# The first triangle-times-decays product of each lane, moved from four GpSimd steps to one wide VectorE step, with a new order of the two lanes' steps

## What was changed

The product for the first sequence leaves GpSimd's list (two lanes x four instructions of 128x128) and becomes one VectorE instruction of 128x512 per lane, placed between `m_dt` and `m_silu`. The strings of all five engines are new. In the stretch that follows, among others: VectorE of lane 1 does its new step ahead of `m_skip` of lane 0, lane 0's first norm rows go ahead of `m_dtx` of lane 1, and TensorE does `m_gram` and `m_z` of lane 1 after `m_yb1` of lane 0. TensorE's string has 16 constant matmuls ahead of the first `d` where it had 15.

```diff
-                 ... m_dt_done m_decay m_xh m_gram_sb ...
+                 ... m_dt_done m_decay m_rd0 m_xh m_gram_sb ...
...
-    "pool": "m_rstd m_rd0 x_k_r1 x_k_m x_k_l n0_rstd c_mask c_resid n1_rstd f_weighted n2_rstd l_resid "
+    "pool": "m_rstd x_k_r1 x_k_m x_k_l n0_rstd c_mask c_resid n1_rstd f_weighted n2_rstd l_resid "
...
 TURNS = {
-    "sp": "01010101",
+    "sp": "10100101",
     "pe":
-        "0000010ffff1101gg0ggg0101010000bbbbbb0011110011011010ddd1ddddd0ddd0dd1dd011dddddd1dd0d01dd0dd0000100"
-        "10001g000000010100001011111110111110011110101110101ffffffff001011001010ff1010ggggggg0111ffff0111bb10"
-        "1c01001000e10fff0ffff01c0111d110110010001001000000001001100111011101110010001111111011111111",
+        "0000001ffffff1011ggggg00100eeee0000101b011110011011010ddd1ddddd0ddd0dd1dd011dddddd1dd0d01dd0dd000010"
+        "010001h000000010001001011111110111110011110101110101ffffffff001011001010ff1010ggggggg0111ffff0111bb1"
+        "01c01001000e10fff0ffff01c0111d111010010001000100000001001111011101100011101001011111110111111",
     "dve":
-        "0010100001010001010110011011000100101001001001101011011011101011000111000100011010011110001101000011"
-        "011111111100001011001000101011101011011101",
+        "0010100000101000101101100101110001001010010010011010110110111010110001110001000110100111100011010000"
+        "11011111111100001010101010010011110101011101",
     "act":
-        "0000001010101011000101111100110100110001100000101110110010110101100001111111000000000011111111010100"
-        "001101110111",
+        "0000001010011011001001101110110010110001100000101101110001110101100001111111000000000011111111010100"
+        "001110111011",
-    "pool": "010011000010111011000111100101",
+    "pool": "0010001010111011000110101101",
 }
...
+            def m_rd0(g):
+
+                dve.wait_ge(*at(g, "m_decay"))
+                dve.tensor_tensor(decays(g, 0), spread(tri, 1, HS), spread(sm[5][g][:, 0:HS], 2, P), ALU.mult)\
+                   .then_inc(sig("m_rd0", g), 1)
...
-                m_stats, m_norm, m_dt_rows, m_dt_one, m_taps, m_dt, m_silu, m_gram, m_sz, m_dtx,
+                m_stats, m_norm, m_dt_rows, m_dt_one, m_taps, m_dt, m_rd0, m_silu, m_gram, m_sz, m_dtx,
...
-            def m_rd0(g):
-
-                pool.wait_ge(*loaded("shapes"))
-                pool.wait_ge(*at(g, "m_decay"))
-                apart(pool)
-                for h in range(HS):
-                    last = pool.tensor_scalar(decays(g, 0)[:, h, :], tri, sm[5][g][:, h:h + 1], 0.0, ALU.mult, ALU.add)
-                last.then_inc(sig("m_rd0", g), 1)
...
             run("pool", [
-                m_rstd, m_rd0, set_values, x_kparts,
+                m_rstd, set_values, x_kparts,
```

More of the change, by code:

```diff
@@ L95 @@
                  " m_dt_one m_dt_den m_dt_rec"
-                 " m_tap03 m_tap13 m_tap02 m_tap12 m_tap01 m_tap11 m_dt_ratio m_dt_log1p m_dt_done m_decay m_xh m_gram_sb m_sz m_dtx0 m_dtx1 m_mix0 m_mix1"
+                 " m_tap03 m_tap13 m_tap02 m_tap12 m_tap01 m_tap11 m_dt_ratio m_dt_log1p m_dt_done m_decay m_rd0 m_xh m_gram_sb m_sz m_dtx0 m_dtx1 m_mix0 m_mix1"
                  " m_skip0 m_skip1 m_gate",
     "norm_dve": " ".join(f"n{n}_res n{n}_stats0 n{n}_stats1 n{n}_mom n{n}_row0 n{n}_row1" for n in range(6)),
-    "pool": "m_rstd m_rd0 x_k_r1 x_k_m x_k_l n0_rstd c_mask c_resid n1_rstd f_weighted n2_rstd l_resid "
+    "pool": "m_rstd x_k_r1 x_k_m x_k_l n0_rstd c_mask c_resid n1_rstd f_weighted n2_rstd l_resid "
             "n3_rstd x_resid n4_rstd n5_rstd",
```

## What the kernel has to compute

```python
dt = jax.nn.softplus(dt_raw + dt_bias)
dA = jnp.exp(-jnp.exp(A_log) * dt)
dtx = dt[..., None] * xh

def step(h, inp):
    dA_t, dtx_t, B_t, C_t = inp
    h = h * dA_t[:, :, None, None] + dtx_t[..., None] * B_t[:, :, None, :]
    y_t = jnp.einsum('bhpn,bhn->bhp', h, C_t)
    return (h, y_t)
...
x = _layernorm(x + _L0_attn_ref(x, ...), axis=-1)
x = _layernorm(x + _L0_xattn_ref(x, ctx_1024, mask_BxS2_bk0, ...), axis=-1)
x = _layernorm(x + _L0_ffn_ref(x, ...), axis=-1)
...
```

## The kernel as it stood

| | |
|---|---|
| time, median of 3 runs | 146.97 us (146.83 to 147.2) |
| time of the profiled execution | 146.93 us |
| its span on the slowest core | 145.0 us (cores: 144.2 to 145.0) |
| busy PE, share of the span | 134.0 us, 92% |
| busy DVE (VectorE) | 90.9 us, 63% |
| busy ACT (ScalarE) | 70.4 us, 49% |
| busy POOL (GpSimd) | 29.3 us, 20% |
| L1574, `m_rd0`: 8 steps of 128x128 on GpSimd | 4.1 us, mean 529 ns |
| L423, the constant matmuls, 78 of them | 21.2 us busy |
| chain that ended last, by engine | PE 63%, DVE 20%, ACT 8%, issue 4%, POOL 2% |

### One profiled run, no edit

The page is one execution under the profiler, slowest core; times in us unless marked ns, Lnnn a source line. Parts: engine busy times, 40 slices in busy tenths (PEclk is TensorE's granted clock), DMA queues, the critical chain, the costliest instruction groups (busy, mean ns, idle before and its releaser), DMA issues.

```text
span 145.0 us, 3147 instructions; the slowest of 8 cores (144.2 to 145.0 us)
## 1 busy us (share of the span) xinstructions
PE 134.0 (92%) x1215; PEld 93.7 (65%) x1215; DVE 90.9 (63%) x324; ACT 70.4 (49%) x156; POOL 29.3 (20%) x48
## 2 busy tenths in 40 slices
PE   6979999999989999999999999998999999999950
PEld 2466476576445656876776595465546787998950
DVE  1558889849587468344564587994844086443882
ACT  3058979571120793255713445128829873383200
POOL 8310506772311300212001300410001001000011
PEclk9999999999999999999999999999999999999998
DMA  4959999998720000000000000000000000000002
GB/s 111 159 108 362 332 351 309 327 368 247 175 42 5 0 0 0 7 0 5 0 0 5 0 0 5 0 2 5 5 5 5 0 0 0 7 0 0 0 0 72
DMA packets 4758, 10.93 MB, mean 75 GB/s; under 512 B 514, under 2 KB 3528, under 8 KB 4360
## 3 DMA queue, kind: packets, MB, share of 16 engines
q1 hardware_dynamic: 4744, 10.74, 25.1%
HBM read 9.66 MB, written 1.05 MB: 74 GB/s over the span
## 4 chain that ended last, share of the span: by engine, by line
PE 63%; DVE 20%; ACT 8%; issue 4%; POOL 2%; POOLq 1%; DVEq 0%; ACTq 0%
PE bank L851 8%; PE bank L870 6%; PE bank L659 6%; DVE sm L913 5%; PE bank L423 4%; PE bank L411 4%; PE bank L430 4%; PE bank L738 3%; DVE A L974 3%; PE bank L448 3%; PE bank L435 3%; PE bank L630 3%; PE bank L642 2%; POOL sm L1557 2%; ACT L1338 2%
## 5 line engine op out<-in xcount | busy, mean ns | idle before, releaser
L1557 POOL TENSOR_TENSOR sm<-mv,neg_half 128x2 f32<-128x2 f32 x12 | 8.3, 695 | 75.2 <-DVE mv L921 75.2
L423 PE MATMUL bank<-warm 128*128 128x512 bf16 x78 | 21.2, 380 | 0.0
L1517 ACT ACTIVATE HF<-bank,w_shapes 128x256 f32<-128x256 f32 x24 | 9.6, 479 | 8.7 <-PE bank L851 6.9
L913 DVE TENSOR_REDUCE sm<-bank 128x4 f32<-128x512 f32 (+2 forms) x20 | 11.0, 601 | 3.9 <-PE bank L761 2.1
L851 PE MATMUL bank<-T,w_mixture 128*128 128x256 f32 x48 | 12.7, 387 | 0.0
L1353 ACT ACTIVATE A<-bank 128x256 f32<-128x256 f32 (+1 forms) x12 | 4.6, 383 | 15.7 <-PE bank L659 7.5
L1338 ACT ACT_TABLE_LOAD x9 | 11.5, 1283 | 0.9 <-PEq L1683 0.7
L870 PE MATMUL bank<-w_mixture,HF 128*128 128x128 f32 x96 | 11.9, 276 | 0.0
L870 PEld LDWEIGHTS bank<-w_mixture,HF 128*128 128x128 f32 x96 | 11.7, 192 | 0.3
L423 PEld LDWEIGHTS bank<-warm 128*128 128x128 bf16 x78 | 7.4, 100 | 5.5 <-issue 0.4
L1353 ACT ACTIVATE T<-bank 128x256 f32<-128x256 f32 x10 | 3.8, 384 | 14.3 <-PE bank L430 14.3
(11 more groups left out here) (217 smaller groups left out, 268.0 us busy)
## 6 DMA issues: line engine op xcount, KB each, us to landing
w_choice<-in_w_choice SPq DMA_DIRECT2D x1, 2064.0 KB, 13.4
w_choice_down<-in_w_choice_down SPq DMA_DIRECT2D x1, 2048.0 KB, 18.9
w_mixture<-in_w_mixture SPq DMA_DIRECT2D x1, 1552.0 KB, 22.9
KS<-k_parts SPq DMA_DIRECT2D x4, 192.0 KB, 4.3
w_select<-in_w_select SPq DMA_DIRECT2D x1, 672.0 KB, 19.8
k_parts<-KPART SPq DMA_DIRECT2D x4, 128.0 KB, 4.2
w_cross<-in_w_cross SPq DMA_DIRECT2D x1, 384.0 KB, 9.3
X<-in_x SPq DMA_DIRECT2D x2, 128.0 KB, 3.8
```

The source lines that it names most:

```text
L423: mm(bank[g][k][:], dense[:, 0:P], dense, start=True, stop=True)
L913: return dve.tensor_reduce(out_, in_, AX.X, op, negate=negate)
L1517: act.activation(HFW[g][:, e % 4, f * W:(f + 1) * W], bank[g][e % 2][:, f * W:(f + 1) * W], ACT.Gelu, bias=piece["b1"][:, FT1 * e + f:FT1 ...
L1557: pool.tensor_tensor(sm[6][g][:, 0:GB], mv[g][:, :, 1], neg_half[:], ALU.pow)\
```

## Measured

Run time went up by 0.67%.

With the change the kernel takes 148.32 us (148.16 to 148.94, 10 runs). Its ratio to the kernel before is 1.0067 (95% interval 1.0037 to 1.0097), so it is slower by about 0.98 us. The profiled span of the slowest core went from 145.0 to 146.2 us, and the median of either die's cores from 144.6 to 145.7 and 145.6 us. (The median of before that was taken beside these runs, 147.41 us, contains a few disturbed ones; the ratio leaves them out.)

A forecast was written before the change was run, and what follows sets the result against it. In the first 35 us the order of dependent steps was taken to set the time, with VectorE out of room. The terms +0.1 + 0.5 - 0.3 summed to +0.3 us, giving 147.3 us, range 146.3 to 147.9 us.

The forecast's parts named there:

- The removal from GpSimd gives close to nothing: First 35 us, GpSimd: its product steps were not last in lane 0 and ran in shadow in lane 1; gain close to nothing.
- Lane 1's product costs 0.5 us until lane 0's skip: VectorE ahead of lane 0's skip, which had waited only 0.16 us: 0.5 us lost on the way to the first norm.
- Lane 0's product costs 0.1 us: VectorE ahead of the first mix: the 0.59 us wait there takes most of the product up, 0.1 us lost.
- The new order regains 0.3 us: At lane 0's first norm: its rows, ready at 27.91 but started at 28.23 us, no longer wait behind lane 1's steps; 0.3 us regained.
- The sum holds these three terms and no others: Whole kernel: +0.1 + 0.5 - 0.3 = +0.3 us, carried to the end since both lanes are late alike.
- The last block can't win anything back: Last block, 115 to 138 us: TensorE is busy 23.00 of 23.00 us with the same work, so its new order regains nothing.

## Looking back

### Why the prediction was wrong

The main cause of the 0.98 us is that a step which nobody waited for on GpSimd became a step on VectorE, which had no room for it. With all the new orders but the products left on GpSimd the kernel took 147.11 us, ratio 1.0006; with the products on VectorE and the old orders it took 148.55 us, ratio 1.0106. By the intervals in the traces the two products make 0.59 us of the loss directly, ahead of lane 0's skip; 0.14 us comes from the new times of GpSimd's work, and 0.31 us from a gap whose cause isn't known. The order isn't what made it slower; by the same intervals it took back 0.22 us of the loss.

The steps of the prediction, one by one:

- *The removal from GpSimd gives close to nothing.* Right: no interval of the changed kernel is shorter than before. Before the change, lane 0's exponential waited for ScalarE's table load, not for GpSimd.
- *Lane 1's product costs 0.5 us until lane 0's skip, as VectorE had waited only 0.16 us there.* Right: it took 0.69 us, and with the old orders the second product made the skip 0.48 us later than the first alone. With both and the new orders it takes 12.46 us from the first tap to the skip instead of 11.87.
- *Lane 0's product costs 0.1 us, as the 0.59 us that VectorE waited ahead of the first mix takes most of it up.* Right in size, by luck in part: that wait took nothing up. With lane 0's product alone on VectorE and the old orders it was 0.65 us, and the product cost 0.38 us, since a small exponential of lane 1, ahead of lane 0's tanh in ScalarE's list, waited for the late VectorE, and the mix waited for ScalarE. With the new orders the wait is 0.17 us with the product on VectorE or on GpSimd. What makes room is the new order: VectorE waits 0.77 us for that exponential, and the product fell into this wait. That ScalarE's string is the part of the new order that does it is read from the traces; it wasn't changed alone.
- *The new order regains 0.3 us, as lane 0's norm rows go first.* This is the step that failed. The rows did start with less delay than the skip, 0.35 us later than before and not 0.62, but nothing waited for them. On TensorE the transpose that takes them (L430) stands behind lane 0's output product (L535), which waits for lane 0's gate, lane 1's transposes (L490), which wait for lane 1's silu, lane 1's exponent products (L499) and a key product. The chain that ended last, of the changed kernel (start, length, what):

```profile
24.50 0.73 DVE A L1076
25.22 0.04 issue
25.27 1.16 PE bank L535 x8
26.43 0.58 PE bank L490 x4
27.01 1.72 PE bank L499 x4
28.73 0.59 PE bank L435 x2
29.32 0.21 PE bank L548
29.53 0.63 PE bank L549 x2
30.16 0.22 PE bank L430 x2
```

  The rows were done at 29.36 us (28.58 + 0.78), and the transpose (L430) comes at 30.16, after the bias product. Before it was the same: rows done at 28.82 us, transpose on the chain at 29.38 us. With the new orders and the products on GpSimd the rows started 16.90 us after the first tap instead of 17.12, 0.22 us sooner, and the bias product ahead of the transpose still came 0.13 us later. I had looked at how long the rows stood behind VectorE's other work, and not at who waited for them.
- *The sum holds these three terms and no others.* Also wrong. The 0.3 us not regained and two costs left out make up the miss. First, 0.14 us: GpSimd, rid of the products, did its work on lane 0's key parts earlier, at the very time of VectorE's gate and silu, and lane 1's silu took 1.16 us instead of 0.68. With GpSimd's step held until silu was done, silu took 0.68 us and the path was 0.14 us shorter. Second, 0.31 us: the gap in lane 1's top-k, which all runs with both products on VectorE have and the others don't, the one with a single product included; why it comes with them isn't known.
- *The last block can't win anything back.* Right: TensorE is busy 23.00 of 23.00 us there after the change as before, and the interval over it is 74.11 us against 74.10.

The sum as measured is +0.10 + 0.49 + 0.14 + 0.31 + 0.08 for small rest = +1.12 us in the slowest cores' traces, against 0.98 us (0.54 to 1.43 by the interval of the ratio) in the timed runs; the prediction had +0.3. What the new order brings is in these terms already: with the old one the sum of the same intervals is 125.17 us, against 124.95 with the new and 123.83 before. The new order gains 0.27 us ahead of lane 0's skip (12.46 against 12.73 us), where ScalarE's order is what the traces show at work, and loses 0.05 us behind it; the norm rows have no part in it.

On the held-up silu the Trainium skill has a rule, SBUF — State Buffer, section "Who interferes with whom": a VectorE instruction with two inputs in SBUF contends with a GpSimd instruction that reads SBUF. The trace agrees: silu reads two operands from SBUF and was stretched by 0.48 us. The skip, whose third operand, beside one tile and a column in SBUF, comes from PSUM, took 0.86 us beside a GpSimd step that ran from 23.50 to 24.21 us, and 0.87 us where GpSimd was idle (both products moved, old orders). The page's summary for kernel authors adds that the second one to issue waits until the first has finished. That fits the changed kernel: GpSimd's step, 0.67 us by itself, began at 24.75 us under the gate and ended at 25.75, and silu, 0.68 us by itself, ended at 26.30. It doesn't fit the kernel before, where GpSimd's last product step began at 24.02 us, ahead of silu at 24.51, and silu kept its 0.68 us.

### What to carry to other kernels

Before a step is moved off an engine that is idle, ask whether anyone waited for it there: 4.1 us of GpSimd work fell away here and no interval became shorter, while the receiving engine, 7.29 us busy of 8.00, got two steps of 0.69 us and passed on 0.59 us at once. Idle time that an engine shows ahead of a step is room only if what it waits for there doesn't itself wait for that engine: lane 0's 0.59 us took up nothing, as ScalarE came later by as much as VectorE did. A gain from reordering counts only if the consumer of what comes sooner stands ready: look in the chain at what the consumer's engine did before it. And an engine that is relieved does its other work at new times, so ask what that will run beside.

### What the runs showed of the hardware that was not expected

- VectorE and GpSimd held each other up in whole steps: silu 1.16 instead of 0.68 us, GpSimd's subtraction 1.00 or 1.17 instead of 0.67 us, depending on which of its steps met the gate and silu. Before the change it was GpSimd alone that lost. Its products, on no path that mattered, ran beside the same two steps; the last of lane 1's four took 1.32 us where the others took 0.37, and gate and silu took 0.70 and 0.68 us:

```profile
L1574 POOL TENSOR_SCALAR PT<-w_shapes,sm x8: 369/372/1322, 14.7 to 24.0; 128x128 f32<-128x128 f32 x8
```

  What decides which engine gets in first isn't shown.
- Lane 0's two norm rows took 0.78 us where a GpSimd step on a single partition (L1587, 1x256) began 0.05 us after them (at 28.63 us), and 0.59 us before the change, where it had begun 0.24 us ahead of them. The kernels divide the same way: 0.78 us in all with the new order, 0.59 us in all with the old one. This was read from the traces alone, and whether that GpSimd step is the cause wasn't tested.
- A gap of 0.31 to 0.33 us inside one top-k replacement, at the same step on all 8 cores, came with both products on VectorE, in the old order and in the new one, and stayed when GpSimd's step was held and when eight empty instructions were put ahead. It isn't there with one product on VectorE, with the order alone, or with two empty instructions in the kernel before. The Trainium skill, Runtime: NRT & Kernel Launch, section "Instruction fetch mechanics", says that instructions are fetched in blocks of 256 and that crossing a boundary is mostly hidden. A boundary in VectorE's own list would have to move with that list; the runs with empty instructions speak against it. The traces also record the packets of instructions themselves. In the four kernels with the gap none is under way in the 9.8 us ahead of it, on any core, and the next one starts 0.64 to 0.97 us after the gap has ended. In all eight kernels, with the gap and without, a packet of 8192 bytes starts 0.96 to 1.32 us after the value load in question ends. So VectorE doesn't wait there for a packet that the trace shows; whether the gap has to do with fetching in another way, or with another engine's fetching, wasn't tried.
